# The doubling steps of a triangular inverse take two chunks per 128x128 product and add onto the inverse in a PSUM bank of its own

## The diff under test

The two products of a level work on pairs of chunks: the odd blocks of two chunks are packed side by side in one 128x128 operand. GpSimd packs `Bo` for all six levels from `Braw`; ScalarE writes `T` with the even and the odd halves of two chunks apart; the odd halves are transposed into bank `PO` and copied to `Ro`. The second product adds its result onto the even blocks of the inverse, which stays in its own PSUM bank `PT_` (`start=False`). The mask of `Ym` is over 2x128 columns, the first copy of `T` moves from VectorE to ScalarE, and the finished inverse is transposed and copied to `Rf` at the head of the next iteration. The gate's and two small products' places in PSUM move from bank 4 to `PD`, with waits to match, and some buffers are shared (`E` with `earg`, `junk` with `on`).

```diff
+    def packed(w):
+        return np.where(row // w == col // w, -1.0, 0.0)
...
+        R0 = sb("R0", [D, NC, D])
+        Bo = sb("Bo", [D, 2, len(LEVELS), 2, D])
+        Ro = sb("Ro", [D, 2, D])
...
-        PR, PT_, PM = bank[2:5]
-        PY = PT_
+        PY, PT_, PO = bank[2:5]
         CW, CO, PD = bank[5:8]
...
+        def blocks(ap, l, odd):
+            return ap.rearrange("p (n t w) -> p n t w", t=2, w=LEVELS[l])[:, :, odd, :]
+        def halves(ap, l):
+            return ap.rearrange("p (n t w) -> p t n w", t=2, w=LEVELS[l])
+        def half(odd, a):
+            at = (2 * odd + a) * D
+            return T[:, :, :].rearrange("p c d -> p (c d)")[:, at:at + D]
...
# GpSimd, product stage, after R0
+                    for l in range(len(LEVELS)):
+                        a = pool.tensor_copy(Bo[:, q % 2, l].rearrange("p a (h w) -> p (a h) w", w=LEVELS[l]),
+                                             blocks(Braw[:, :, :].rearrange("p c d -> p (c d)"), l, 1))
+                    a.then_inc(s["bo_ready"], 1)
...
# TensorE, invert stage, odd slots
-                    for c in range(NC):
-                        if l < L - 1:
-                            mm = pe.matmul(PY[:, cols(c)], Bt[:, q % 2, c], T[:, c], start=True, stop=True)
...
+                    for a in range(2):
+                        mm = pe.matmul(PY[:, cols(a)], Bo[:, q % 2, l, a], half(0, a), start=True, stop=True)
                     mm.then_inc(y_p, 1)
-                    if 0 < l < L - 1:
...
-                        for c in range(NC):
-                            mm = pe.transpose(PR[:, cols(c)], T[:, c], ident)
-                        mm.then_inc(r_p, 1)
+                    for a in range(2):
+                        mm = pe.transpose(PO[:, cols(a)], half(1, a), ident)
+                    mm.then_inc(r_p, 1)
...
# TensorE, invert stage, even slots
-                        for c in range(NC):
-                            if l < L - 2:
-                                mm = pe.matmul(PT_[:, cols(c)], R[:, c], Ym[:, c], start=True, stop=True)
...
+                    for a in range(2):
+                        mm = pe.matmul(blocks(PT_[:, 2 * D * a:2 * D * (a + 1)], l, 0), Ro[:, a], Ym[:, a],
+                                       start=False, stop=True, skip_group_check=True)
+                    mm.then_inc(t_p, 1)
+
+            def inverse_out(n, q, j):
+                pe.wait_ge(t_ready, n * len(LEVELS) + len(LEVELS))
+                for c in range(NC):
+                    mm = pe.transpose(PO[:, cols(c)], T[:, c], ident)
+                mm.then_inc(r_p, 1)
...
# ScalarE, invert stage: even slots, then odd slots
+                    if l < L:
+                        a = act.activation(T[:, :, :].rearrange("p (t a) (h w) -> p t (a h) w", t=2, w=LEVELS[l]),
+                                           halves(PT_[:, :], l), ACT.Copy)
+                    else:
+                        a = act.activation(T[:, :, :], chunks(PT_[:, :]), ACT.Copy)
+                    a.then_inc(t_ready if l else t0_ready, 1)
+                else:
+                    l = slot // 2
+                    act.wait_ge(r_p, n * (L + 1) + l + 1)
+                    act.activation(Ro[:, :, :], chunks(PO[:, 0:2 * D]), ACT.Copy).then_inc(r_ready, 1)
+
+            def inverse_out(n, q, j):
+                act.wait_ge(r_p, (n + 1) * (len(LEVELS) + 1))
+                act.activation(Rf[:, q % 2], chunks(PO[:, :]), ACT.Copy).then_inc(r_ready, 1)
...
# VectorE, invert stage
-                if slot == 0:
-                    dve.wait_ge(s["t0_p"], n + 1)
-                    dve.tensor_copy(T[:, :, :], chunks(PT_[:, :])).then_inc(t0_ready, 1)
...
+                    dve.tensor_tensor(Ym[:, :, :], chunks(PY[:, 0:2 * D]), cst[:, at:at + D].unsqueeze(1).broadcast_to([D, 2, D]),
+                                      ALU.mult).then_inc(ym_ready, 1)
...
# TensorE and ScalarE, at the head of every iteration
+                if scan:
+                    inverse_out(*scan)
                 for slot in range(SLOTS):
...
# waits for the bank PD: gate products (project), G (product), both transposes of finish
+                    if not (isinstance(n, int) and n < STAGES - 2):
+                        pe.wait_ge(s["h2_ready"], n - (STAGES - 3))
...
+                    if not (isinstance(n, int) and n < STAGES - 2):
+                        pe.wait_ge(s["lg_ready"], n - (STAGES - 3))
...
+                    if not (isinstance(n, int) and n >= SEQS - (STAGES - 3)):
+                        pe.wait_ge(s["epsq_ready"], n + STAGES - 2)
...
+                    if not (isinstance(n, int) and n >= SEQS - (STAGES - 2)):
+                        pe.wait_ge(s["gate_ready"], n + STAGES - 1)
```

More of the change, by code:

```diff
@@ L82, in shape_constants @@
         doubling(1).T,
-    ] + [doubling(w) for w in LEVELS]
+    ] + [packed(w) for w in LEVELS]
     return np.concatenate([b.astype(np.float32) for b in blocks], axis=1)
@@ L150, in tower @@
         earg = sb("earg", [D, NC, D])
-        E = sb("E", [D, NC, D])
+        E = earg
         Ec = sb("Ec", [D, NC, D])
@@ L160, in tower @@
         Braw = sb("Braw", [D, NC, D])
-        Bt = sb("Bt", [D, 2, NC, D])
-        R0 = sb("R0", [D, 2, NC, D])
-        Rl = sb("Rl", [D, 2, NC, D])
+        R0 = sb("R0", [D, NC, D])
+        Bo = sb("Bo", [D, 2, len(LEVELS), 2, D])
+        Ro = sb("Ro", [D, 2, D])
         Rf = sb("Rf", [D, 2, NC, D])
         T = sb("T", [D, NC, D])
-        Ym = sb("Ym", [D, NC, D])
+        Ym = sb("Ym", [D, 2, D])
         S = sb("S", [D, D])
@@ L172, in tower @@
         O = sb("O", [D, 2, NC, D])
-        junk = sb("junk", [D, NC, D])
         so = sb("so", [D, NC])
@@ L178, in tower @@
         on = sb("on", [D, NC, D])
+        junk = on
         onT = sb("onT", [D, TOKENS])
@@ L186, in tower @@
         lg = sb("lg", [EXPERTS, 2, TOKENS])
-        K2 = Rl[:, :, :, :].rearrange("p a c d -> p a (c d)")
-        r2 = Bt[:, :, :, :].rearrange("p a c d -> p a (c d)")
-        gates2 = R0[:, :, :, :].rearrange("p a c d -> p a (c d)")
+        K2, r2, gates2 = (Bo[:, :, :, :, :].rearrange("p b l a d -> p (b l a d)")[:, 2 * TOKENS * i:2 * TOKENS * (i + 1)]
+                          .rearrange("p (a t) -> p a t", a=2) for i in range(3))
         work2 = Rf[:, :, :, :].rearrange("p a c d -> p a (c d)")
@@ L210, in tower @@
         PA = bank[0:2]
-        PR, PT_, PM = bank[2:5]
-        PY = PT_
+        PY, PT_, PO = bank[2:5]
         CW, CO, PD = bank[5:8]
         KS, US, SS = CW[:, 0:D], CW[:, D:2 * D], CW[:, 2 * D:3 * D]
-        SS_P = PM[:, 2 * D:2 * D + NC]
-        G_P = PM[:, 3 * D:3 * D + NC]
+        SS_P = PD[:, 2 * D:2 * D + NC]
+        G_P = PD[:, 3 * D:3 * D + NC]
         GATE = D + 2
@@ L238, in tower @@
             gdiff_ready gexp_ready kdec_ready earg_ready E_ready Ec_ready gam_ready gam_tok_ready
-            qg_ready kk_p kq_p braw_ready bt_ready PT_ready r0_ready ktm_p vtm_p kd_ready vn_ready
+            qg_ready kk_p kq_p braw_ready bt_ready bo_ready PT_ready r0_ready ktm_p vtm_p kd_ready vn_ready
             t0_p O_ready o_sq ms1_ready rstd_ready on_ready on_tp onT_ready
@@ L402, in iteration @@
                     pool.wait_ge(s["braw_ready"], n + 1)
+                    if not (isinstance(n, int) and n == 0):
+                        pool.wait_ge(s["t0_p"], n)
                     pool.sem_inc(passed, 1)
-                    pool.affine_select(out=Bt[:, q % 2], in_=Braw[:, :, :], compare_op=ALU.not_equal, fill=1.0,
+                    pool.affine_select(out=R0[:, :, :], in_=Braw[:, :, :], compare_op=ALU.not_equal, fill=1.0,
                                        base=0, pattern=[[0, NC], [-1, D]],
@@ L428, in iteration @@
                         pool.wait_ge(cst_in, 16)
-                    pool.tensor_tensor(R0[:, q % 2], Bt[:, q % 2],
+                    pool.tensor_tensor(R0[:, :, :], R0[:, :, :],
                                        cst[:, C_PAIR:C_PAIR + D].unsqueeze(1).broadcast_to([D, NC, D]),
                                        ALU.mult).then_inc(s["r0_ready"], 1)
+                    if not (isinstance(n, int) and n < 2):
+                        pool.wait_ge(y_p, (n - 1) * len(LEVELS))
+                        pool.sem_inc(passed, 1)
+                    for l in range(len(LEVELS)):
+                        a = pool.tensor_copy(Bo[:, q % 2, l].rearrange("p a (h w) -> p (a h) w", w=LEVELS[l]),
+                                             blocks(Braw[:, :, :].rearrange("p c d -> p (c d)"), l, 1))
+                    a.then_inc(s["bo_ready"], 1)
                 if project:
@@ L491, in project_part @@
                     wait_prior("epsq_ready", n)
+                    if not (isinstance(n, int) and n < STAGES - 2):
+                        pe.wait_ge(s["h2_ready"], n - (STAGES - 3))
                     for c in range(NC):
-                        at = PA[0][:, c * GATE:c * GATE + GATE] if c < NC - 1 else PM[:, 0:GATE]
```

(72 more changed lines are left out.)

## The program it belongs to

```python
def step(S, inp):                      # gated delta net, token by token
    q_t, k_t, v_t, g_t, b_t = inp
    S = S * jnp.exp(g_t)[..., None, None]
    kv = jnp.einsum('bhk,bhkv->bhv', k_t, S)
    dv = (v_t - kv) * b_t[..., None]
    S = S + k_t[..., None] * dv[..., None, :]
    o_t = jnp.einsum('bhk,bhkv->bhv', q_t, S)
    return (S, o_t)
...
h = jnp.take(idx2vec, x, axis=0)
h = h + gated_delta_net(layernorm(h), ...)      # projections, 4-tap convolutions, step, gate, output projection
h = h + experts(layernorm(h), ...)              # 8 experts, Sinkhorn gates, top 64 tokens per expert and batch
```

## Baseline

| | before |
|---|---|
| median of 3 runs | 1407.48 us |
| span of the profiled execution | 1405.9 us |
| TensorE matmul busy (PE) | 1262.9 us, 90% of the span |
| TensorE weight load busy (PEld) | 985.6 us, 70% |
| VectorE busy (DVE) | 1095.4 us, 78% |
| ScalarE busy (ACT) | 749.5 us, 53% |
| GpSimd busy (POOL) | 649.3 us, 46% |
| chain that ended last | PE 37%, DVE 30%, issue 15%, POOL 12%, ACT 4% |

### Its profile

The page is one execution under the profiler, slowest core; times in us unless marked ns, Lnnn a source line. Parts: engine busy times, 40 slices in busy tenths (PEclk is TensorE's granted clock), DMA queues, the critical chain, the costliest instruction groups (busy, mean ns, idle before and its releaser), DMA issues.

```text
span 1405.9 us, 26628 instructions
## 1 busy us (share of the span) xinstructions
PE 1262.9 (90%) x8312; PEld 985.6 (70%) x8312; DVE 1095.4 (78%) x3448; ACT 749.5 (53%) x1956; POOL 649.3 (46%) x645
## 2 busy tenths in 40 slices
PE   2789999999999999999999999999974947999997
PEld 1578878888888888888888888888863833444443
DVE  2678888888888888888888887888642267888886
ACT  2455666666556666655666665655431003666664
POOL 4444444555454445555544445543210002777776
PEclk9999999999999999999999999999995558999999
DMA  2000000001000000000000000100001000222221
GB/s 79 31 17 16 24 31 25 24 30 34 24 24 24 33 24 26 31 31 24 24 25 32 24 27 26 34 25 10 17 9 61 0 1 23 75 75 75 80 78 44
DMA packets 36167, 46.28 MB, mean 33 GB/s; under 512 B 4432, under 2 KB 20944, under 8 KB 36048
## 3 DMA queue, kind: packets, MB, share of 16 engines
q1 hardware_dynamic: 31952, 36.33, 7.8%
q0 software_dynamic: 4096, 8.40, 2.1%
HBM read 19.02 MB, written 17.30 MB: 26 GB/s over the span
## 4 chain that ended last, share of the span: by engine, by line
PE 37%; DVE 30%; issue 15%; POOL 12%; ACT 4%; DMA 1%; DVEq 1%; POOLq 0%; ACTq 0%; SPq 0%
PE bank L551 5%; DVE x L878 4%; DVE st L864 3%; DVE conv_k L887 3%; PE bank L573 3%; POOL Vn L448 3%; POOL Vn L445 3%; POOL Vn L446 3%; PE bank L634 2%; DVE conv_v L887 2%; PE bank L485 2%; POOL qg L454 2%; PE bank L505 2%; PE bank L702 2%; PE bank L482 2%
## 5 line engine op out<-in xcount | busy, mean ns | idle before, releaser
L702 PE MATMUL bank<-w,kT 128*128 128x512 f32 x512 | 221.4, 594 | 1.0 <-DVE wt L1143 1.0
L374 POOL TENSOR_TENSOR rstd<-ms,minus_half 128x4 f32<-128x4 f32 x32 | 32.2, 1007 | 350.1 <-DVE ms L1028 350.1
L702 PEld LDWEIGHTS bank<-w,kT 128*128 128x128 f32 x512 | 95.3, 189 | 126.6 <-issue 103.6
L551 PE MATMUL bank<-T,Bt 128*128 128x128 f32 x1280 | 178.1, 282 | 4.8 <-ACT T L768 2.1
L551 PEld LDWEIGHTS bank<-T,Bt 128*128 128x128 f32 x1280 | 157.7, 192 | 28.1 <-ACT T L768 18.5
L387 POOL DMA_INDIRECT h_in<-table_dram,idx x128 | 125.1, 977 | 57.6 <-issue 31.1
L1000 DVE TENSOR_TENSOR Ym<-bank,cst 128x512 f32<-128x512 f32 x160 | 109.2, 683 | 40.8 <-PE bank L551 40.8
L844 ACT ACTIVATE Kd<-bank,gcur 128x128 f32<-128x128 f32 x256 | 68.3, 408 | 134.6 <-PE bank L702 94.5
L768 ACT ACTIVATE T<-bank 128x512 f32<-128x512 f32 x128 | 76.5, 597 | 116.7 <-PE bank L573 116.7
L573 PE MATMUL bank<-Ym,Rl 128*128 128x128 f32 x768 | 108.2, 284 | 26.0 <-DVE Ym L1000 16.5
L782 ACT ACTIVATE Rl<-bank 128x512 f32<-128x512 f32 x128 | 75.9, 593 | 92.6 <-PE bank L560 92.6
(11 more groups left out here) (181 smaller groups left out, 3204.0 us busy)
## 6 DMA issues: line engine op xcount, KB each, us to landing
hall<-h_in SPq DMA_DIRECT2D x32, 256.0 KB, 2.3
x_dram<-x2T SPq DMA_DIRECT2D x32, 256.0 KB, 2.0
kT<-x_dram SPq DMA_DIRECT2D x32, 256.0 KB, 2.7
out_dram<-qg SPq DMA_DIRECT2D x32, 256.0 KB, 2.4
h_in<-table_dram,idx POOLq DMA_INDIRECT x128, 2.5
w<-weights_dram SPq DMA_DIRECT2D x1, 844.5 KB, 4.7
cst<-consts_dram SPq DMA_DIRECT2D x1, 768.0 KB, 6.1
logit_dram<-lg SPq DMA_DIRECT2D x32, 16.0 KB
```

The source lines that it names most:

```text
L374: pool.tensor_tensor(dst, src, minus_half[:, :], ALU.pow).then_inc(dst_ready, 1)
L551: mm = pe.matmul(PY[:, cols(c)], Bt[:, q % 2, c], T[:, c], start=True, stop=True)
L702: mm = pe.matmul(bank[2 * c + k][:, :], xb[:, q, c * D:c * D + D], w[:, W_EXP + PE_BANK * k:W_EXP + PE_BANK * (k + 1)], start=True, stop=True)
```

## On the chip

Run time went up by 0.52%.

The changed kernel takes 1414.7 us (median of 4 runs, 1414.35 to 1416.17), against 1407.85 us for the kernel before in the same comparison: a ratio of 1.0052, 95% interval 1.0038 to 1.0065. It is a little slower, where 6.6% faster was forecast.

A forecast was written before the change was run, and what follows sets the result against it. TensorE and VectorE were taken to bind, VectorE alone after the change: its 25 us plus 3 us waiting is 28 us, 2.9 us less, times 32 is 93 us. Forecast 1315 us, between 1272 and 1360.

The forecast's parts named there:

- TensorE works about 28 us of the 31 and VectorE 27: both bind, TensorE first.: Whole pipeline iteration of about 31 us: TensorE at 96% and VectorE at 88% both limit it, TensorE first.
- the 2.9 us forecast per iteration: Per full iteration: 28 us expected after the change, 2.9 us less than before.
- The sizes of the work removed: Per iteration: TensorE's inverse falls from 12.9 to 7.5 us, 5.4 us less; VectorE loses 2 us through smaller `Ym` and `T`'s copy.
- The sum: Whole kernel: 2.9 us saved per iteration, times 32 iterations, is 93 us.
- VectorE's 25 us plus about 3 us of waiting like today's: Iteration after the change: VectorE binds with 25 us of work, its waiting stays about 3 us, 28 us in all.
- The wait at the head of the iteration: Head of an iteration: last copy of `T`, four transposes, copy to `Rf` add about 1 us, when VectorE has little else.
- The scenario given for slower: GpSimd's strided copies at 2.5 us outlast its idle time; first Y product waits about 1 us longer; about 1440 us; chance 0.05.

## Looking back

### Why the prediction was wrong

The main cause: VectorE, not TensorE, sets the pace in 21 of an iteration's 31 us, and what the change took off VectorE came back to it as waits: per iteration its work fell by 1.9 us and its waits grew by 2.6 us. An iteration has two stretches: 21 us from the finish stage's power on GpSimd to the gate's activation on ScalarE, and 10 us from the gate to the next power. TensorE's weight loads, which tell its pace, fall from 25.8 to 20.8 us per iteration, and 4.9 of these 5.0 us lie in the first stretch, where VectorE was busy for 20.1 us. With 3.0 us of TensorE's products of the inverse left out of the kernel before, and nothing else changed, its full iterations took 31.37 us on average against 31.23 us. And where TensorE's clock fell to half in the first stretch of the changed kernel, that stretch still took 20.5 us; behind the gate the same fall made 11.5 to 12.4 us of 10.7.

- "TensorE works about 28 us of the 31 and VectorE 27: both bind, TensorE first." This step failed. It took an engine's busy share over the whole iteration for what binds it. The chain of the kernel before runs along TensorE for the 10 us behind the gate and along VectorE for most of the other 21, and the change left TensorE's work in those 10 us as it was (7.69 and 7.59 us of weight loads). About 1 us of the 2.9 us forecast per iteration stood on this step (31 us less VectorE's 27 of work and 3 of waiting), the other 2 us on VectorE's work.
- The sizes of the work removed were right: 5.4 us of TensorE's time were forecast and 5.0 measured, 2 us of VectorE's and 1.9 measured. The sum took this times 32 iterations, of which 27 are full ones; 27 times 2.9 us are 78 us, not 93.
- "VectorE's 25 us plus about 3 us of waiting like today's" was the term of the sum that failed. VectorE's main waits grew from 3.0 to 5.6 us per iteration, so its 1.9 us less of work bought nothing. Where one of these waits is taken away, part of the saving is there: with the gathers issued early in both kernels the first stretch takes 20.0 us after the change for 20.9 before it.
- The wait at the head of the iteration was foreseen, about 1 us for a copy of T, four transposes and the copy to Rf. It was held to be harmless, being where VectorE has little else to do. But the 10 us around the end of an iteration became 10.7 us: ScalarE's work in them rose from 7.68 to 9.41 us. With the first copy of T and the copy to Rf given to VectorE and the last Ro copied ahead of the gate, the changed kernel took 1398.1 us instead of 1414.7 us; these 10.7 us became 10.4 us, and the clock fell behind the gate in 2 of 27 iterations instead of 11.
- Not foreseen: the gather. Its four row loads are issued behind a power that waits for VectorE, and land just when VectorE comes for them. After the change VectorE waited 13.2 us for them in 500 us (before 1.6 us). With some of TensorE's products left out of the kernel before it waited 8.3 us, so part of what TensorE's saving is worth may be lost there, up to 0.4 us per iteration. With the loads issued ahead of that power the changed kernel took 1380.7 us, 1.9% less than the kernel before; the same edit in the kernel before brought 0.5% (1401.6 us). So with the gathers early in both, the change saves 20.9 us, where 93 us were forecast.
- Not foreseen: TensorE, which now waits more, had its granted clock fall to half behind the gate in 11 of 27 iterations, which then took 32.1 to 32.9 us (one 33.7) instead of 31.2 to 31.4. With twelve products of a tile of zeros per iteration added in its waits nearly all iterations were at full clock, and the changed kernel took 1401.7 us instead of 1414.7 us.
- The scenario given for slower, GpSimd's strided copies at 2.5 us each, did not happen: they take 0.40 us, less than the half of 1.04 us forecast (six of which are 3.1 us, not 3.3).

The gains of these edits overlap and are not to be added up: the early gather also ended the half clock. With the early gather and the moved copies together the kernel took 1382.4 us, and an iteration still takes 30.3 to 30.4 us at full clock. That VectorE's queue and, behind the gate, ScalarE's and TensorE's make up what remains is read from the traces; no run cut VectorE's work alone.

### What to carry to other kernels

Cut an iteration at events that recur and follow the chain through each stretch: a saving counts only where the chain runs along that engine, and an average over the iteration (here TensorE 96%, VectorE 88%) hides that. Busy time by stretch is not enough either: in the 21 us that VectorE set, TensorE's products looked as full (20.2 us) as VectorE (20.1 us). A stretch in which an engine happens to run slower, here at half clock, is a free test of whether it sets the pace. Where in-order queues are interlocked, ask what arrives just in time today (here a gather) and which queue gets the copies that a saving brings along. To learn what an engine's saving is worth, leave that work out of the old kernel first; here such a run left a full iteration no shorter and showed the gather coming onto the path.

### What the runs showed of the hardware

TensorE's clock fell after short waits; just before the fall shown here the longest was 1.82 us, for VectorE's `W`. The kernel after in four windows, the fourth from another iteration (window and its length, busy time and count of TensorE's products, its weight loads, VectorE, ScalarE, GpSimd, then granted clock, DMA share, GB/s):

```profile
508.20:510.20 2.00, 0.49 (x2) 0.30 (x2) 1.97 (x6) 0.16 (x1) 0.98 (x1) 1.00 0.29 110
510.20:512.20 2.00, 1.69 (x12) 1.69 (x13) 1.81 (x11) 0.71 (x2) 0.15 (x1) 0.82 0.00 0
512.20:514.20 2.00, 2.00 (x11) 2.00 (x11) 1.97 (x4) 0.00 (x0) 2.00 (x3) 0.50 0.00 0
...
606.00:608.00 2.00, 0.49 (x2) 0.30 (x2) 1.97 (x6) 0.08 (x1) 1.06 (x2) 1.00 0.29 112
```

TensorE had been busy 0.49 of 2 us; soon after the granted clock was 0.50, the lower of its two levels (1.2 for 2.4 GHz), though work had come back. The Trainium skill, "TensorE: Matmul & The Clock Gate", Part 1, says that the gate sets the clock by how busy the engine has been recently; the trace agrees, and so does the run that became 13 us faster with added products. But the same wait stood in the iteration of the last row, and there the clock stayed at 1.00; what decides between the two is not shown. What the fall cost in the changed kernel depended on the stretch: nothing where VectorE set the pace (20.54 us at 0.92, 20.47 to 20.65 us at 1.00), 0.8 to 1.6 us behind the gate.

A VectorE operation took longer beside GpSimd. The finish stage's normalization, four instructions, in a full iteration of the kernel after, then in the draining of its pipeline, where GpSimd is quiet, and in a full iteration of the kernel before (timeline: start us, duration us):

```profile
614.00 2.41 DVE L900 TENSOR_SCALAR x<-hall,mv,rs 128x128 f32 x4
...
1059.12 1.11 DVE L900 TENSOR_SCALAR x<-hall,mv,rs 128x128 f32<-128x128 f32 x4
...
607.28 2.88 DVE L878 TENSOR_SCALAR x<-hall,mv,rs 128x128 f32 x4
```

The same work takes 2.41 us while GpSimd runs its product of R0 and the copies to Bo, and 1.11 us alone; no wait is shown for the difference. That the added copies to Bo cost VectorE time does not follow: in the kernel before, with the product of R0 and the squares of q on GpSimd beside it, it took 2.88 us. The Trainium skill, "SBUF — State Buffer", section "Who interferes with whom", says that a `tensor_scalar` can need the port pair that VectorE and GpSimd share, and that whichever of the two comes second then waits until the other's instruction ends; the durations agree with that, but no run here moved these instructions apart.
